# First key products beside the mix, a norm behind the last reciprocal, DMA transposes in the channel mix

## What was changed

Transposes of projection chunk 5 are spread over the slots up to Q4 instead of K5, and the loads of the value and query weights are issued four units earlier. Of the three norms behind the last exponentials, tile 1's moves behind the last logarithm, reciprocal and scalings, and tile 0's transpose copies come before them. In the channel mix, chunk 0's first four key units run as one group, one input block at a time, ahead of the last turns, with banks 2, 3, 0 and 1. From tile 4 on the transposes are done by DMA into `xT`, a chunk ahead, and the shifted copy reads `xT` instead of PSUM.

```diff
-        lo, hi = (5 if c == 2 else first[lo]), first[("K", c)]
+        lo, hi = (5 if c == 2 else first[lo]), first[("Q", 4) if c == 5 else ("K", c)]
...
-        if (kind, c, i) == ("K", 1, 4):
+        if (kind, c, i) == ("K", 0, 4):
             for j in range(8):
                 load_w("wv", wv_h, j, kst[j] if j < 2 else vst[j - 2], w_cast["wk", j, 1] if j < 2 else None)
...
-                ahead_norm()
-                log_den(NB - 1)
-                recip(NB - 1)
+                norm_act("H")
+                norm_act(0)
+                run["end"] = (log_den, recip, scale)
...
+            tx_tok[t] = P.op("tensor", [nm_tok[t], tr_free.get(tb, e_last)], pe)
+
+        def tr_dma(t):
+            i, c, tt = order[t], t // 2, t % 2
+            tx_tok[t] = P.dma("sync", "d_tc%d" % (t % 4), [nm_tok[t], mix_tok.get(c - 2)],
+                              lambda e: e.dma_start_transpose(
+                                  ap(xT[c % 2], tt * 128, [[256, 8], [1, 128]]), xn2[i % 3][:]))
+
+        def first_prev():
+            ev_tok["H"] = P.op("scalar", [tx_tok["H"]], lambda e: e.activation(
+                ap(pT[0], 0, [[256, 8]]), ap_bf16_cols(0, 0), AF.Identity, scale=cvec[:, 32:33]))
+
+        def x_part(t):
+            tb, c, tt = (2 if t == 1 else order[t] % 2), t // 2, t % 2
+            P.op("scalar", [tx_tok[t], mix_tok.get(c - 2)], lambda e: e.activation(
+                ap(xT[c % 2], tt * 128, [[256, 8], [1, 128]]), bank16(tb)[:, 0:1024], AF.Copy))
+
+        def prev_part(t):
+            tb, c, tt = (2 if t == 1 else order[t] % 2), t // 2, t % 2
             n = 128 if tt == 0 else 127
-            ev_tok[t] = P.op("scalar", [], lambda e: e.activation(
-                ap(pT[c % 2], tt * 128 + 1, [[256, 8], [1, n]]),
-                src[:, 0:1024].rearrange("p (j n) -> p j n", j=8)[:, :, 0:n], AF.Copy))
+            if t < 4:
+                src = bank16(tb)[:, 0:1024].rearrange("p (j n) -> p j n", j=8)
+                rows, end = src[:, :, 0:n], src[:, :, 127]
+            else:
+                rows, end = ap(xT[c % 2], tt * 128, [[256, 8], [1, n]]), ap(xT[c % 2], tt * 128 + 127, [[256, 8]])
+            ev_tok[t] = P.op("scalar", [tx_tok[t], mix_tok.get(c - 2)], lambda e: e.activation(
+                ap(pT[c % 2], tt * 128 + 1, [[256, 8], [1, n]]), rows, AF.Copy))
             if tt == 1 and c + 1 < 8:
                 ev_tok[t] = P.op("scalar", [mix_tok.get(c - 1)], lambda e: e.activation(
+                    ap(pT[(c + 1) % 2], 0, [[256, 8]]), end, AF.Copy))
...
-                mix_tok[c, col] = P.op("vector", [td, units.get(c - 2)], lambda e, s=s, cj=cj:
+                mix_tok[c, col, cj] = mix_tok[c, col] = P.op("vector", [td, units.get(c - 2)], lambda e, s=s, cj=cj:
...
-            b, cp = ffn_bank(), c % 2
+            b, cp = (2, 3, 0, 1)[dj % 4] if c == 0 else ffn_bank(), c % 2
...
+        def k_u_first():
+            banks = (2, 3, 0, 1)
+            for cj in range(8):
+                for dj, b in enumerate(banks):
+                    k_unit[0] = k_unit["first", dj] = P.op(
+                        "tensor", [wf_load[0], mix_tok[0, 24, cj], fbank[b]], lambda e, b=b, dj=dj, cj=cj: e.matmul(
+                            bank(b, 256), wkT[:, cj * D + dj * 128:cj * D + dj * 128 + 128],
+                            xk[0][:, cj * 256:(cj + 1) * 256], start=(cj == 0), stop=(cj == 7)))
+            for dj, b in enumerate(banks):
+                relu_tok[dj] = P.op("scalar", [k_unit["first", dj]], lambda e, b=b, dj=dj: e.activation(
+                    rl[dj][:], bank(b, 256), AF.Relu))
+                fbank[b] = relu_tok[dj]
+                if dj >= 1:
+                    k_sq(0, dj - 1)
...
+        log_den, recip, scale = run["end"]
         context(0)
         pre_tr("H")
         context(1)
         pre_tr(0)
+        first_prev()
+        x_part(0)
+        log_den(NB - 1)
+        recip(NB - 1)
+        scale(NB - 1, 0)
+        scale(NB - 1, 1)
+        norm_act(1)
+        prev_part(0)
         context(2)
+        context(3)
+        context(4)
         pre_tr(1)
-        for i in range(3, LAG):
+        x_part(1)
+        prev_part(1)
+        for i in range(5, LAG):
             context(i)
         for hf in range(2):
             for q in range(2):
                 st["evacuate"](last, hf, q)
         mix(0, 24)
         load_wf(2, wvT, c_pe[8 * 32 + 23, 1])
+        fbank[0], fbank[1], fbank[2], fbank[3] = ev_tok["H"], ev_tok[0], ev_tok[1], e_last
+        k_u_first()
         for q in range(2):
             st["turn"](last, q)
             st["natural"](last, q)
             st["store_ctx"](last, q)
-        fbank[2], fbank[3] = ev_tok[1], e_last
...
-                k_u(c, dj)
-                if dj >= 1:
-                    k_sq(c, dj - 1)
+                if c or dj > 3:
+                    k_u(c, dj)
+                    if dj >= 1:
+                        k_sq(c, dj - 1)
...
-                    pre_tr(2 * nxt + i // 2)
+                    t = 2 * nxt + i // 2
+                    if c == 0:
+                        tr_free[order[t] % 2] = fbank[order[t] % 2]
+                        pre_tr(t)
+                        x_part(t)
+                    prev_part(t)
             if nxt < 8:
                 mix(nxt, 24)
             for i in range(4):
                 v_u(c, i // 2, i % 2)
                 if nx2 < 8 and i in (0, 2):
                     norm_act(2 * nx2 + i // 2)
+                    tr_dma(2 * nx2 + i // 2)
```

More of the change, by code:

```diff
@@ L580, in ahead_stat @@
             aggr2[t], rstd2[t] = stats_end(x1[xslot[t]], order[t], None)
[L582 to L585, removed]
     def attention(safe):
@@ L809, in attention @@
                 store_ctx(prev, m % 32)
-            if j == 2 and 1 <= b <= NB:
+            if j == 2 and 1 <= b < NB:
                 scale(b - 1, 0)
@@ L818, in attention @@
                     nbias_op(1)
-            if j == 3 and 1 <= b <= NB:
+            if j == 3 and 1 <= b < NB:
                 scale(b - 1, 1)
@@ L828, in channel_mix @@
         c_pe, e_last = st["c_pe"], st["e_act"][NIT - 1, 1]
+        tr_free = {}
         def pre_tr(t):
@@ L836, in pe @@
                 for j in range(8):
-                    r = e.transpose(bank16(tb)[:, j * 128:(j + 1) * 128], xn2[i % 3][:, j * 128:(j + 1) * 128], ident[:])
-                return r
[L839 to L849, removed]
-            n = 128 if tt == 0 else 127
-            ev_tok[t] = P.op("scalar", [], lambda e: e.activation(
-                ap(pT[c % 2], tt * 128 + 1, [[256, 8], [1, n]]),
-                src[:, 0:1024].rearrange("p (j n) -> p j n", j=8)[:, :, 0:n], AF.Copy))
+                    r = e.transpose(bank16(tb)[:, j * 128:(j + 1) * 128],
+                                    xn2[i % 3][:, j * 128:(j + 1) * 128], ident[:])
@@ L854, in pre_tr @@
             if tt == 1 and c + 1 < 8:
                 ev_tok[t] = P.op("scalar", [mix_tok.get(c - 1)], lambda e: e.activation(
-                    ap(pT[(c + 1) % 2], 0, [[256, 8]]), ap_bf16_cols(tb, 127), AF.Copy))
+                    ap(pT[(c + 1) % 2], 0, [[256, 8]]), end, AF.Copy))
         def ap_bf16_cols(b, col):
@@ L875, in channel_mix @@
         fbank = {}
-        frot = [0]
+        frot = [2]
         def ffn_bank():
```

## What the kernel has to compute

```python
x = x + attn(layernorm(x), Wq, bq, Wk, bk, Wv, bv)
x = x + ffn(layernorm(x), W_r, W_k, W_v, mu_r, mu_k)
# attn, x is (4, 4096, 1024), 8 heads of 128:
scores = jnp.einsum('bngh,bmgh->bnmg', q, k) / 32
probs = jax.nn.softmax(scores, axis=-1)      # over the heads g
ctx = jnp.einsum('bnmg,bmgh->bngh', probs, v)
# ffn, the channel mix:
x_prev = x shifted by one token, zeros first
xr = mu_r * x + (1 - mu_r) * x_prev
xk = mu_k * x + (1 - mu_k) * x_prev
out = sigmoid(xr @ W_r.T) * (square(relu(xk @ W_k.T)) @ W_v.T)
```

## The kernel as it stood

| what | value |
|---|---|
| median of 3 runs | 1149.43 us (1147.73 to 1150.03) |
| the profiled execution's own time | 1149.88 us |
| its span, slowest core | 1148.3 us (all cores 1144.0 to 1148.3) |
| TensorE matmul busy | 1001.2 us (87%) |
| VectorE busy | 906.7 us (79%) |
| ScalarE busy | 849.7 us (74%) |
| mean granted TensorE clock, slowest core | 0.986 |
| share of TensorE in the chain that ended last | 64% |

### One profiled run, no edit

One profiled execution on the slowest core, in us unless ns is written; L12 is line 12 of the kernel. 1 busy time (PEld: TensorE's weight loads), 2 busy tenths in 40 slices (PEclk: granted clock), 3 DMA queues, 4 the chain that ended last, 5 costly groups with the idle time before them and its releaser, 6 DMA issues.

```text
span 1148.3 us, 20477 instructions; the slowest of 8 cores (1144.0 to 1148.3 us)
## 1 busy us (share of the span) xinstructions
PE 1001.2 (87%) x7386; PEld 675.1 (59%) x7386; DVE 906.7 (79%) x936; ACT 849.7 (74%) x1123; POOL 77.8 (7%) x144
## 2 busy tenths in 40 slices
PE   4899999999988788788888878888788877999998
PEld 2444444444456666666766667666676666556654
DVE  5614754745469999999999999999999998667654
ACT  2581131224379999999999999999999996765652
POOL 2200000011000000000000000000000102100100
PEclk9899999989989999999999999999999998999999
DMA  8682534673001222203223023221220555222201
GB/s 255 213 270 65 116 89 80 122 151 87 1 1 19 59 43 51 55 16 68 43 60 51 11 60 52 59 43 16 62 43 2 136 169 169 85 75 105 80 38 75
DMA packets 52550, 91.70 MB, mean 80 GB/s; under 512 B 33484, under 2 KB 33612, under 8 KB 51280
## 3 DMA queue, kind: packets, MB, share of 16 engines
q1 hardware_dynamic: 49088, 75.65, 23.3%
q0 software_dynamic: 3360, 14.70, 8.1%
HBM read 70.40 MB, written 36.73 MB: 93 GB/s over the span
## 4 chain that ended last, share of the span: by engine, by line
PE 64%; ACT 20%; issue 8%; DVE 7%; DMA 1%; ACTq 0%; POOL 0%; SPq 0%; DVEq 0%; POOLq 0%
PE ps L367 22%; PE ps L635 15%; PE ps L700 10%; ACT eg L649 8%; PE ps L889 5%; ACT rr L683 5%; PE ps L909 5%; PE ps L923 5%; ACT den L679 5%; DVE cx L731 2%; DVE d L663 1%; DVE eg L689 1%; PE ps L605 1%; ACT cx L715 1%; DVE bn L255 1%
## 5 line engine op out<-in xcount | busy, mean ns | idle before, releaser
L649 ACT ACTIVATE eg<-ps 128x912 bf16<-128x912 f32 x576 | 508.3, 931 | 11.8 <-PE ps L635 11.8
L700 PE MATMUL ps<-eg,vN 128*128 128x228 bf16 x2304 | 316.6, 262 | 62.7 <-DVE eg L689 58.3
L635 PE MATMUL ps<-qsl,kT 128*128 128x228 bf16 x2304 | 321.8, 261 | 47.3 <-ACT eg L649 46.6
L689 DVE TENSOR_TENSOR eg<-eg,rr 128x3648 bf16<-128x3648 bf16 x144 | 295.8, 2055 | 7.2 <-ACT rr L683 5.8
L700 PEld LDWEIGHTS ps<-eg,vN 128*128 128x128 bf16 x2304 | 220.5, 98 | 83.5 <-issue 77.5
L635 PEld LDWEIGHTS ps<-qsl,kT 128*128 128x128 bf16 x2304 | 194.1, 97 | 127.9 <-issue 104.9
L663 DVE TENSOR_TENSOR d<-eg 128x1824 bf16<-128x1824 bf16 x144 | 158.7, 1102 | 0.0
L367 PE MATMUL ps<-xnT,wk 128*128 128x512 bf16 x480 | 110.5, 391 | 3.2 <-DMA xnT<-xn 1.9
L323 ACT ACTIVATE kT<-ps,cvecsb 128x512 bf16<-128x512 f32 x64 | 43.7, 687 | 79.4 <-PE ps L367 71.6
L367 PE MATMUL ps<-wv,xnT 128*128 128x512 bf16 x448 | 98.0, 379 | 1.9 <-ACT wv L232 1.9
L329 ACT ACTIVATE qst<-ps,cvecsb 128x512 bf16<-128x512 f32 (+1 forms) x40 | 23.6, 603 | 95.5 <-PE ps L367 80.5
(11 more groups left out here) (70 smaller groups left out, 819.5 us busy)
## 6 DMA issues: line engine op xcount, KB each, us to landing
xt<-x SPq DMA_DIRECT2D x26, 512.0 KB, 5.2
x<-x1d SPq DMA_DIRECT2D x17, 512.0 KB, 6.4
x1d<-x SPq DMA_DIRECT2D x9, 912.0 KB, 8.7
x1d<-cx POOLq DMA_DIRECT2D x18, 456.0 KB, 6.9
out<-x SPq DMA_DIRECT2D x16, 512.0 KB, 3.0
qd<-qst SPq DMA_DIRECT2D x5, 1024.0 KB, 4.5
kst<-wk SPq DMA_DIRECT2D x16, 256.0 KB, 13.3
kst<-wq SPq DMA_DIRECT2D x8, 512.0 KB, 16.7
```

The costliest lines, as they stand in the source:

```text
L635: r = e.matmul(ps[:, (g // 2) * 512 + (g % 2) * W:(g // 2) * 512 + (g % 2) * W + W], kT[:, k * D + g * 128:k * D + g * 128 + 128], qsl[sl ...
L649: e_act[n, hf] = P.op("scalar", [tok, free], lambda e: e.activation(dst, src, AF.Exp, scale=1.0 / 32.0))
L689: u_tok[q] = P.op("vector", [r_tok[b]], lambda e: e.tensor_tensor(dst, dst, ap(rr[b % 2], h * 2 * W, [[W, 2], [0, 8], [1, W]]), op=OP.mult))
L700: r = e.matmul(ps[:, o:o + W], vN[:, k * D + g * 128:k * D + g * 128 + 128], src[:, (n % 2) * GW + g * W:(n % 2) * GW + (g + 1) * W], star ...
```

## A guess before measuring

In the channel mix TensorE alone was taken to set the time. Gains of 5.4 (DMA transposes), 1.9 (projection) and 1.9 us (handover, net) sum to 9.2: 1149.4 - 9.2 = 1140.2 us, range 1137.0 to 1144.0.

## On the chip

About level: a run takes 0.49% less time than it did.

With the change the kernel took 1142.85 us (median), against 1148.79 us before in the runs beside it: ratio 0.9951, interval 0.9941 to 0.9961, so 5.6 us less by the ratio (4.5 to 6.8). All ratios here leave out the executions in which the cores of one die ran at a lower clock than the others. The slowest core's span fell from 1148.3 to 1142.9 us; over all eight cores the median span fell from 1144.7 to 1139.8 us, 4.9 us.

What follows compares the result with a forecast made beforehand.

Steps and rivals of the forecast that it cites:

- The DMA transposes: Channel mix, chunks 2 to 7: twelve transpose batches of 0.45 us leave TensorE's chain, 5.4 us gained, with no wait expected.
- the way in which the prediction saw the kernel end slower: Channel mix: six chunks each wait 2 us for output stores, 12 us lost, 1152 us; slower by over 0.2%: chance 0.04.
- The projection: Projection: chunk 5's transposes come several units earlier, so TensorE's 1.9 us idle for one DMA transpose comes back.
- the earlier loads of the weights would give nothing: Projection: loading value weights earlier should give nothing, because the last cast stands behind an eviction on ScalarE.
- The norm behind the reciprocal: End of attention: second tile's norm (1.24 us) behind last logarithm and reciprocal brings last scalings and context products 1.2 us earlier.
- The key products fill the idle 1.34 us: Before the turns after attention: key products fill the 1.34 us in which TensorE waited for ScalarE.
- The cost on GpSimd: Handover: context reaches its store about 2 us later, next tile's statistics queue behind and hold up a transpose; 0.6 us lost.
- the first term: Channel mix: the 5.4 us from handing twelve batches of TensorE transposes to DMA.
- Both other terms: Projection 1.9 us for the transpose wait; end of attention 1.9 us net, 2.5 us gained less 0.6 lost on GpSimd.

## Looking back

### Why the prediction held, and where its terms were off

**The main cause.** The change made the kernel 5.6 us faster (ratio 0.9951) because twelve batches of eight transposes left TensorE for DMA in the channel mix, where TensorE has no gaps. With this part alone on the kernel before, the ratio was 0.9948 (0.9930 to 0.9965), and on every trace with it the stretch from chunk 1's first xr product to the end went from 149.3 to 143.9 us. The other two parts, each alone, gave 1.0003 (0.9994 to 1.0013) for the projection and 0.9994 (0.9985 to 1.0004) for the handover from attention to channel mix.

**The DMA transposes, forecast 5.4 us: right.** 12 x 0.45 = 5.4 us was forecast, 5.3 us measured by the cut of the traces, 6.0 us by the ratio. The prediction had them land in time, about 10 us ahead of ScalarE's reading. They landed in 3.4 us in the median, 4.7 at worst, and the first reader came 13.7 us after the first issue. That they share a queue with the output stores, the way in which the prediction saw the kernel end slower, cost nothing, since each transpose starts one chunk ahead. The Trainium skill, page "DMA: Bandwidth & Descriptors", section "DMA Transpose (X-bar)", says that a plain DMA transpose can be issued from the Sync or Scalar queue but not from GpSimd; the trace agrees in that all twelve stand in SyncE's queue, and no run here tried another.

**The projection, forecast 1.9 us: wrong.** The prediction counted TensorE's wait for chunk 5's last transpose as time won. That wait (0.9 to 1.9 us by core) did go. But the step failed that nothing else would end where it ended. With the transposes closer together, two of VectorE's norms wait for a buffer that a transpose still reads (3.5 to 5.6 and 5.2 to 6.2 us by core with this part alone), its queue then has V4's evictions and a 4.4 us maximum to make up for, and TensorE waits for these evictions in Q4, 0 to 1.8 us in total by core.

What was left of the gain, if any, was given back ahead of chunk 7's transposes, which wait for VectorE's norms: TensorE starts the first of them 187.24 us after the first V product in the median of 32 cores (the four kernels with this part) and 187.17 us in the median of 24 (the three without it). Its wait there is 1.0 to 2.7 us by core with the change, and 1.0 to 1.5 us before. VectorE's queue had stood for transposes there too, already before the change (its timeline on core 3, before):

```profile
244.15 0.81 DVE L280 TENSOR_SCALAR xn<-xt,mv,rstd 128x1024 bf16<-128x1024 f32 x1 [3.53 <-DMA xnT<-xn]
250.83 0.81 DVE L280 TENSOR_SCALAR xn<-xt,mv,rstd 128x1024 bf16<-128x1024 f32 x1 [5.86 <-DMA xnT<-xn]
```

Two norms of chunk 6 stand 9.4 us for transposes to land; evictions, a maximum and chunk 7's first norm queue behind them. So from the middle of the projection on TensorE waits for VectorE's queue, and VectorE for the DMA transposes to give back one of its two buffers. More buffers were not tried, so this link is read from the order of VectorE's queue and not shown by a run. Moving the maximum over chunk 4's keys one group of units later shows the hand-on of the wait: chunk 5 then started at 154.00 us in the median, with the clock at 1.00 on all cores, the next wait grew to 2.5 to 4.0 us, chunk 7's first transpose came at 186.91 us, and the kernel was 0.25% slower than before, for which no trace shows the reason. The statement that the earlier loads of the weights would give nothing agrees with the trace (TensorE's 1.9 us wait for ScalarE's last cast of the value weights stands on every core before and after), but they were not tried alone.

**The norm behind the reciprocal, forecast 1.2 us: about right there, but it doesn't reach the end.** With the second tile's norm behind the last reciprocal and scalings, the last context products were to come 1.2 us earlier. The reciprocal and the scalings did start 1.2 us earlier against the end of the denominators (956.76 - 955.61 = 1.15 us after it, where it was 957.54 - 955.19 = 2.35). The last context product started only 0.6 us earlier on the cores whose clock had recovered soon (15.39 us after the last scores product, 15.98 before) and 1.8 us earlier on the four cores where it had not. In all four kernels with the old order here, 7 of 32 cores took 15.56 us, 15 took 15.98, and 10 took 17.07 to 17.23; with the new order 31 of 32 took 15.39 to 15.55. So the gain was 0.2 to 1.8 us by core. After the change TensorE is itself late: it runs the preceding products at the lower clock. The clock rows, windows of the slowest core, first before, then after (stretch, length, busy times by engine; the third number from the end is the granted clock):

```profile
957.00:961.00 4.00, 2.92 (x25) 2.12 (x23) 2.62 (x3) 3.91 (x6) 0.00 (x0) 0.66 1.05 344
961.00:966.20 5.20, 5.18 (x32) 4.02 (x30) 5.08 (x8) 1.68 (x4) 0.00 (x0) 0.60 0.92 342
```

```profile
957.00:961.00 4.00, 3.21 (x21) 2.63 (x22) 3.82 (x3) 2.78 (x3) 0.00 (x0) 0.57 1.05 311
961.00:964.30 3.30, 3.30 (x39) 3.20 (x36) 1.50 (x2) 2.06 (x4) 0.00 (x0) 1.00 1.01 339
```

After, the 32 last context products run at 1.00 of the clock and take 3.31 us; before, on its slowest core, they ran at 0.60 in the mean and took 5.37 us. Ahead of them TensorE had sat idle for 2.58 and 1.06 us before, and for 3.15 us in one piece after. The two levels are 1.2 and 2.4 GHz, as the Trainium skill, page "TensorE: Matmul & The Clock Gate", section "What's actually happening", has them; 0.60 in the mean is mostly the lower one.

**The key products fill the idle 1.34 us: mostly wrong.** The prediction had the key products, moved ahead of the turns, start as the last context products end, in the time in which TensorE waited for ScalarE's copies. They started 1.23 us later, because they need the first block of the mix on VectorE. Its difference had started only at 963.65, behind ScalarE's copies of tile 1, and that block ended at 965.49, the products started at 965.74. (The view puts this wait down to one of ScalarE's copies of the context, which the products don't wait for in the program.) In all, the first xr product came 0.5 us earlier against the last context product (9.86 against 10.36 us), and 1.05 us earlier than with the products behind the turns and all else of the change kept (10.91). Counted to chunk 1's first xr product they bring 0.75 us, 48.31 against 49.06 us, and only with GpSimd's queue put right as told next; as the change has them, the stretch is longer with them (49.55 us).

**The cost on GpSimd, forecast 0.6 us: right in kind, too small.** The prediction saw that the context's two stores, now later, would hold up the next tile's statistics and through them a transpose. It did, and cost 1.4 us: from the first xr product to the first product with W_v 9.22 us, before 7.80. With the statistics issued ahead of the stores it was 7.78 to 7.99 us on the eight cores. The two stores take GpSimd 1.81 us. The Trainium skill, page "DMA: Bandwidth & Descriptors", section "SWDGE vs HWDGE vs iDMA", says why they stand there at all: an accumulating DMA is GpSimd's alone, and one of its cores computes the descriptors in software. The trace agrees as far as the 1.81 us of busy time ahead of a 0.67 us operation go.

**The sum.** Forecast 5.4 + 1.9 + 1.9 = 9.2 us and 1140.2 us; measured about 5.3 + 0 + 0 to 0.7 us, and 1142.85 us. The direction was right since the first term is nearly 60% of the sum and held exactly. That the time fell into the range of 1137.0 to 1144.0 us is in part luck: 1149.4 - 5.4 = 1144.0 us, so with the first term alone the forecast stands at the range's edge, and of the 1.15 us by which the time lies inside, 0.6 are there because the kernel before took 1148.79 us in the runs beside it and not 1149.4. Both other terms were counted at the wait that went, not at what would be waited for next.

**What stays open.** The change's sizes below 1 us are read from the traces of single executions, cut at eight cores; how much of the handover's 0.7 us is real the times can't tell. How the loss in the projection divides between waits and the lower clock beside them was not separated.

### What to carry to other kernels

Where one engine has no gaps over a long stretch, work taken off it can be gained whole, if its substitute starts early enough: here 12 x 0.45 us, with DMA transposes a chunk ahead. Where an engine waits now and then for another that is nearly as busy, the wait that the profile names is not the gain; look first at what the releasing engine has queued behind it, and at the next wait for it; here the trace before already showed VectorE standing 9.4 us for two transposes' buffers one chunk later. And when work is moved ahead of a hand-over, follow the engines that do small things in order (here two stores and the statistics of one tile on GpSimd): moving one call there took 1.2 us off the stretch, which the large reordering had left as long as before.

### What the runs showed of the hardware

A DMA transpose of a 128x1024 bf16 tile from SBUF to SBUF landed in 3.0 to 4.7 us in the channel mix, and in 5.1 to 8.1 us in the projection before (medians 3.4 and 5.6, slowest cores), with the same issuing queue and the same size of tile. Why they differ was not tried. Around Q4 in the projection and at the end of the attention the granted clock fell for stretches of different length from core to core in the same execution (with the change, from 225 to 250 us, 0.86 on two cores, 0.93 on one and 1.00 on five), and the cores where it fell were 1 to 2 us behind the others at the end of such a stretch, as much as two of the three parts of the change were meant to bring.
